# A bias that ScalarE writes into the PSUM bank ahead of the output product, in a two-layer graph network

## The chip, the cores and the metric

The kernel runs on one core of one Trainium2 chip. The metric is the device time of one execution in microseconds. Three runs of the kernel before gave 1458.96 to 1462.85, with a median of 1459.33.

## What is computed

There are 100,000 nodes with 64 features each and 25,000 edges with 64 features each, the edges being sorted by target.

```python
h = relu(layernorm(x))
# layer 0: softmax aggregation over the edges of a target, then an MLP with a batch norm
out = agg + h
x = x + relu(batchnorm(out @ W1)) @ W2
# layer 1
h = relu(layernorm(x))
neigh = segment_sum(h[src], dst) / count
x = x + relu(concat([h, neigh]) @ W + b)
```

The change concerns the last line: `W` is 128 x 64 and `b` has 64 elements. The upper half of `W` (`wa_blk` in the kernel, put twice on a diagonal of 128 x 128) multiplies `h`, and the lower half (`wb_blk`) multiplies `neigh`. Only the nodes that have edges, the targets, have a second term.

## The kernel before

**Passes.** The kernel walks the nodes twice and the edges several times. A node chunk has 2,048 rows (16 tiles of 64 columns on 128 partitions), and there are 49 of them. An edge chunk has 14 tiles, and there are 14 for the sources and 14 for the targets. First comes a node pass with a layer norm (`NODES` in `first_nodes` and `node_step`), which ends near 246 us. Edge work with messages, running maxima, sums and the statistics of the batch norm follows until about 660 us. The second node pass (`run(e, NODES, second, ...)`) takes from there to about 1128 us. The second edge pass (`run(e, SECONDS, second, ...)`) takes source and target chunks in turns and ends with scatters of the target rows that GpSimd issues (line 457). The last scatter is issued at 1448.6 us.

**One step of the second passes.** Each engine runs its own list of instructions, written out by hand, and meets the others at semaphores. A step of `second` works on three chunks at once: `now`, `ago` (one behind) and `old` (two behind). Each chunk is cut in two parts, u = 0 and u = 1, of 512 columns (384 for u = 1 of an edge chunk).

- TensorE's order in a step on nodes is `hidden_product(now, 0)` (line 813, 64-row products with W1), `first_product(ago, 1)` (line 851, products with W2), `turn_h1(old, 0)` and `turn_h1(old, 1)` (transposes, line 864), `hidden_product(now, 1)`, `out_product(old, 0)` (lines 877 to 884), `first_product(now, 0)` and `out_product(old, 1)`.
- ScalarE's order is `hidden(now, 0)` (line 1043, batch norm and relu of the hidden product), `copy_h1(old, 0)` and `copy_h1(old, 1)` (line 1050, the transposed h from PSUM to SBUF), `hidden(now, 1)`, `square2(ago)` (line 1056) and `root2(ago)` (line 1060). On edges it also has `copy_h(soon, 0)` and `copy_h(soon, 1)` (line 1036).
- VectorE's order is `first_residual(ago, 1)` (line 1445), `centre2(ago)` (lines 1450 and 1453), `final(old, 0)` (line 1478), `square_sum2(ago)` (line 1459), `first_residual(now, 0)`, `norm2(ago)` (lines 1463 and 1470) and `final(old, 1)`. On edges, `add_agg` (line 1423), the running sum `neighbours` (line 1485) and `mean` (line 1502) come in between.

**The bias before.** `out_product` opens its PSUM group with a bf16 product of a constant and the bias. `bias3` holds three bf16 parts of the bias, in rows 0, 32 and 64, and `ones3` is a 96 x 128 block of ones. The product has 96 rows and 512 (or 384) columns. VectorE makes `bias3` in nine operations (lines 1410 to 1414) just ahead of the second node pass, from a load that SyncE issues behind the edge stores of the pass before. The output banks are `ps_o` (bank 5) and, for u = 1 of a node chunk, `ps_t[1]` (bank 1). On edges both parts use `ps_o`.

```python
e.wait_ge(t1_copied, outs(ch) * 2 + (u + 1))
wait_past(e, fin_done, outs(ch) * 2 + (u - 1 if ch.part is NODES else u))
e.matmul(o_bank(ch, u)[:, 0:n * P], ones3[:, :], bias3[:, 0:n * P], start=True, stop=False, ...)
```

**Loads.** SyncE issues all plain loads and stores in one order of its own. `weights()` is the block of small loads that stands behind the loads of node chunks 0 and 1 of the first pass, and ahead of those of chunks 2, 3 and 4.

Of the kernel before, what the change touches and what calls it, by code (L numbers as in the profile page):

```python
# [27 lines left out]
BF16 = mybir.dt.bfloat16  # L28
I32 = mybir.dt.int32
U8 = mybir.dt.uint8  # L30
ALU = mybir.AluOpType
# [3 lines left out]
P = 128  # L35
# [67 lines left out]
def build(nc, x, src, dst, edge_attr, w_edge, w1, gamma, beta, w2, w_out, b_out, out):  # L103
# [43 lines left out]
    with ExitStack() as ctx:  # L147
        def sb(name, shape, dt=F32):
            return ctx.enter_context(nc.sbuf_tensor(name, shape, dt))

        def sem(name):
            return ctx.enter_context(nc.semaphore(name))
# [4 lines left out]
        def sem4(name):  # L157
# [9 lines left out]
        ones_row = sb("ones_row", [P, P], BF16)  # L167
        ones3 = sb("ones3", [96, P], BF16)
        bias3 = sb("bias3", [96, 8 * D], BF16)
        we_blk = sb("we_blk", [P, P])  # L170
# [44 lines left out]

        bias_part = sb("bias_part", [96, 8 * D], BF16)

# [6 lines left out]
        flt = [reg_m[:, (n + 3) * 2 * P:(n + 4) * 2 * P] for n in range(6)]  # L224
        bias_f = [reg_a[0:96, (8 + n) * BT * D:(8 + n) * BT * D + 8 * D] for n in range(2)]
        first_x = [reg_a[:, (n + 2) * BT * D:(n + 3) * BT * D] for n in range(4)]
# [29 lines left out]
                              "idx_made"))  # L256
        weights_in, bias_made, zeroed, agg_put = \
            (sem(n) for n in ("weights_in", "bias_made", "zeroed", "agg_put"))
        flipped, flags_made, border_set, same_put, same_in = \
# [31 lines left out]
        l_sum, l_centred, l_squared, l_ssq, l_std, l_rstd, l_h = \  # L291
            (sem(n) for n in ("l_sum", "l_centred", "l_squared", "l_ssq", "l_std", "l_rstd", "l_h"))
        t1_done, t1_copied, o_done, fin_done, hs_turned = \
            (sem(n) for n in ("t1_done", "t1_copied", "o_done", "fin_done", "hs_turned"))
# [3 lines left out]

        CONSTS = 28
        WEIGHTS = 11  # L300
# [68 lines left out]
        def _(e):  # L369
# [11 lines left out]

            for m in (ident, swap, flip, blocks, bias3, we_blk, wa_blk, wb_blk):
                note(e.memset(m[:, :], 0.0))
            for m in (ones_col, own_rows, ones_row, ones3):
                note(e.memset(m[:, :], 1.0))
# [80 lines left out]
        def _(e):  # L466
# [37 lines left out]
            def weights():  # L504
# [7 lines left out]
                e.dma_start(gamma_c, gamma.rearrange("(p o) -> p o", o=1)).then_inc(weights_in, 16)  # L512
                e.dma_start(beta_c, beta.rearrange("(p o) -> p o", o=1)).then_inc(weights_in, 16)

            def keep_flags():
# [104 lines left out]
            def dest_io(at):  # L620
# [4 lines left out]
                for c in range(4):  # L625
                    if at(1 - c) and at(2 - c) is None:
# [3 lines left out]


            e.dma_start(bias_f[0].rearrange("p (t d) -> p t d", d=D),
                        b_out.rearrange("(a t d) -> a t d", a=1, t=1).to_broadcast([96, 8, D]))\
                .then_inc(bias_in, 16)

# [62 lines left out]
        def _(e):  # L698
# [141 lines left out]
            e.transpose(ps_t[1][0:HT, 2 * P:2 * P + 2], carry_row[:, 0:HT], ident[0:2, 0:2]).then_inc(cnt_carried, 1)  # L840
            e.wait_ge(bn_ready, 1)


# [24 lines left out]
            def out_product(ch, u):  # L868

                j0, n = quads(ch)[u]  # L870
                if ch.part is NODES and isinstance(ch.c, int) and ch.c == 0:
                    e.wait_ge(bias_made, 3 * 3)
                if is_dest(ch):
                    e.wait_ge(mean_made, ch.w + 1)
                e.wait_ge(t1_copied, outs(ch) * 2 + (u + 1))
                wait_past(e, fin_done, outs(ch) * 2 + (u - 1 if ch.part is NODES else u))
                e.matmul(o_bank(ch, u)[:, 0:n * P], ones3[:, :], bias3[:, 0:n * P], start=True, stop=False,
                         skip_group_check=True)
                for j in range(n):
# [56 lines left out]
        def _(e):  # L936
# [109 lines left out]
            def copy_h1(ch, u):  # L1046
# [3 lines left out]
                e.activation(h1t[u][:, 0:n * P], ps_t1[u][:, 0:n * P], ACT.Copy).then_inc(t1_copied, 1)  # L1050

            def square2(ch):
                n = ch.tiles * D
                e.wait_ge(l_centred, ch.g + 1)
                wait_past(e, l_ssq, ch.g)
                e.activation(sq[:, 0:n], xc[ch.s][:, 0:n], ACT.Square).then_inc(l_squared, 1)  # L1056
# [6 lines left out]
            def second(at):  # L1063
                now, ago, old, soon = at(0), at(-1), at(-2), at(1)
                ahead = now and soon and now.part is not NODES
                if now:
                    hidden(now, 0)
                if old and not is_source(old):
                    copy_h1(old, 0)
                    copy_h1(old, 1)  # L1070
# [4 lines left out]
                if ago:  # L1075
                    square2(ago)
                if ahead:
                    copy_h(soon, 1)
                if ago:
                    root2(ago)  # L1080

            run(e, NODES, second, lag=2, lead=1, unroll=4)
            for u in range(2):
# [5 lines left out]
        def _(e):  # L1089
# [315 lines left out]

            e.wait_ge(bias_in, 16)
            low = 0
            for n, row in enumerate((0, 32, 64)):
                part = bias_part
                e.tensor_copy(part[:, :], bias_f[n % 2]).then_inc(bias_made, 1)  # L1410
                low += 1
                e.wait_ge(bias_made, low)
                e.tensor_copy(bias3[row:row + 1, :], part[row:row + 1, :]).then_inc(bias_made, 1)
                e.tensor_tensor(bias_f[1 - n % 2], bias_f[n % 2], part[:, :], ALU.subtract).then_inc(bias_made, 1)
                low += 2
                e.wait_ge(bias_made, low)


# [135 lines left out]
```

## Time and profile before

| | |
|---|---|
| median of three runs | 1459.33 us |
| the profiled execution | 1462.46 us |
| its span, first to last instruction | 1460.7 us |
| mean granted TensorE clock | 0.845 of full |
| TensorE busy | 1019.9 us (70%) |
| TensorE weight loads | 828.2 us (57%) |
| VectorE busy | 1181.7 us (81%) |
| ScalarE busy | 708.0 us (48%) |
| GpSimd busy | 994.0 us (68%) |

The profile records one execution, so sums are made against its own 1460.7 us span. In a timeline a row gives the start in us, the duration in us, the engine, the line of the kernel, the operation, what it writes and reads, and how many instructions the row merges. In brackets behind that stands the time that the engine was idle ahead of the row, and what ended the wait. PE is TensorE's matmuls, PEld its weight loads, DVE VectorE, ACT ScalarE, POOL GpSimd and SP SyncE. The ends of matmuls are modelled and overlap, so starts are the safer thing to subtract. An fp32 product shows as two instructions. A clock of 1.00 is 2.4 GHz and 0.50 is 1.2 GHz. A row of a stretch gives the stretch, its length, then the busy time of PE, PEld, DVE, ACT and POOL, each with its count of instructions. A row of a queue gives packets, MB and the share of the time of all 16 DMA engines, and a row of an issue ends in KB and us to landing.

### The profile page before, as it was taken

To read this page: it belongs to the slowest core of one execution; us is meant where nothing else is said; L and a number is where in the kernel's file an instruction comes from. 1 tells how busy PE (TensorE), PEld (TensorE's weight loads), DVE (VectorE), ACT (ScalarE), POOL (GpSimd) and SP (SyncE) were. 2 spreads that over 40 slices of the span, in tenths; PEclk is the share of its full clock that TensorE was granted. 3 is DMA by queue.
4 is the path that set the end of the run, shared out by engine and by line. 5 is a ranking of instruction groups with operands and counts; after the bars stand their busy time and mean duration, and the time that the engine had idled before them with its cause. 6 is when DMAs were issued, how large, how long until landed. Compare 5 with 4: busy or idle time off the path is not lost. (4 is left out here: it accounts for less than half of the span.)

```text
span 1460.7 us, 22809 instructions
## 1 busy us (share of the span) xinstructions
PE 1019.9 (70%) x6901; PEld 828.2 (57%) x6901; DVE 1181.7 (81%) x1329; ACT 708.0 (48%) x1643; POOL 994.0 (68%) x1054
## 2 busy tenths in 40 slices
PE   1766666774011113547999999999997999888972
PEld 1666655553011112445777777777776677776761
DVE  4999997888998888985788888888887587877780
ACT  2888886553244442112555555555553444445430
POOL 4777777677877777777777777777700076767675
PEclk9999999898555555555999999999999799999895
DMA  5888888996971113463466666666754445455420
GB/s 141 265 286 284 287 284 269 251 257 220 410 309 50 50 51 122 147 215 94 158 201 198 209 234 222 220 224 228 233 193 136 138 146 169 146 159 163 141 73 16
DMA packets 147790, 277.50 MB, mean 190 GB/s; under 512 B 51192, under 2 KB 81246, under 8 KB 147614
## 3 DMA queue, kind: packets, MB, share of 16 engines
q1 hardware_dynamic: 113022, 227.04, 46.2%
q0 software_dynamic: 34720, 49.90, 12.7%
q8 instruction: 20, 0.33, 0.1%
q14 instruction: 28, 0.23, 0.0%
HBM read 156.42 MB, written 121.97 MB: 191 GB/s over the span
## 5 line engine op out<-in xcount | busy, mean ns | idle before, releaser
L851 PEld LDWEIGHTS psum<-w_sb,yb 128*128 128x128 f32 x2352 | 285.5, 198 | 85.7 <-issue 77.3
L457 POOL DMA_INDIRECT out_dram<-reg_m,put_idx x196 | 196.7, 1003 | 189.1 <-issue 165.7
L851 PE MATMUL psum<-w_sb,yb 128*128 128x64 f32 x2352 | 298.1, 281 | 22.8 <-DVE x1b L1445 16.4
L1043 ACT ACTIVATE yb<-psum,vecs 128x1024 f32<-128x1024 f32 (+1 forms) x154 | 179.2, 1163 | 145.1 <-PE psum L813 144.3
L414 POOL DMA_INDIRECT gb<-in_x_dram,dst_idx x196 | 200.7, 1024 | 61.9 <-issue 61.9
L440 POOL DMA_INDIRECT agg_tab<-reg_m,put_idx x196 | 196.5, 1003 | 62.4 <-issue 62.4
L414 POOL DMA_INDIRECT gb<-in_x_dram,src_idx x196 | 185.5, 946 | 73.5 <-issue 59.4
L414 POOL DMA_INDIRECT gb<-agg_tab,src_idx x196 | 185.4, 946 | 60.9 <-issue 59.4
L716 PE MATMUL psum<-hb 128*128 128x129 f32 x784 | 104.4, 288 | 80.9 <-DVE hb L1171 80.8
L716 PEld LDWEIGHTS psum<-hb 128*128 128x128 f32 x784 | 95.0, 197 | 92.2 <-DVE hb L1171 80.3
L884 PE MATMUL psum<-wa_blk,h1t 128*128 128x128 f32 x980 | 145.1, 280 | 0.0
L783 PE MATMUL psum<-ident,yb 128*128 128x128 f32 x98 | 24.6, 429 | 168.3 <-DVE yb L1285 168.3
L884 PEld LDWEIGHTS psum<-wa_blk,h1t 128*128 128x128 f32 x980 | 137.9, 198 | 2.8
L813 PE MATMUL psum<-reg_a,w_dup 64*128 64x512 f32 x392 | 115.4, 666 | 3.2 <-ACT yb L1043 3.2
L783 PEld LDWEIGHTS psum<-ident,yb 128*128 128x128 f32 x98 | 19.0, 223 | 173.2 <-DVE yb L1285 120.4
L945 ACT ACTIVATE sq<-xc 128x64 f32<-128x64 f32 x392 | 94.3, 241 | 35.9 <-DVE xc L1138 35.1
L1459 DVE TENSOR_REDUCE st<-sq 128x16 f32<-128x1024 f32 (+1 forms) x77 | 89.7, 1165 | 26.5 <-ACT sq L1056 26.5
L1050 ACT ACTIVATE h1t<-psum 128x512 f32<-128x512 f32 x126 | 67.7, 583 | 84.7 <-PE psum L864 84.6
L1445 DVE TENSOR_TENSOR reg_a<-psum,reg_a 128x512 f32<-128x512 f32 x98 | 67.3, 687 | 39.2 <-PE psum L851 39.1
L1171 DVE SCALAR_TENSOR_TENSOR hb<-xc,psum 128x1024 f32<-128x1024 f32 (+1 forms) x77 | 90.2, 1171 | 9.2 <-DVE psum L1150 2.8
L1470 DVE SCALAR_TENSOR_TENSOR hb<-xc,psum 128x1024 f32<-128x1024 f32 (+1 forms) x77 | 90.3, 1173 | 8.8 <-DVE psum L1463 2.8
L1056 ACT ACTIVATE sq<-xc 128x1024 f32<-128x1024 f32 (+1 forms) x77 | 78.2, 1015 | 14.0 <-DVE xc L1453 10.4
(189 smaller groups left out, 2103.6 us busy)
## 6 DMA issues: line engine op xcount, KB each, us to landing
reg_a<-in_x_dram SPq DMA_DIRECT2D x98, 512.0 KB
ht_node<-reg_m SPq DMA_DIRECT2D x49, 512.0 KB, 3.3
reg_a<-ht_node SPq DMA_DIRECT2D x49, 512.0 KB
agg_tab<-zeros SPq DMA_DIRECT2D x50, 500.0 KB, 9.3
out_dram<-reg_a SPq DMA_DIRECT2D x48, 512.0 KB, 3.1
xb<-x_src SPq DMA_DIRECT2D x28, 448.0 KB, 4.3
xb<-x_dst SPq DMA_DIRECT2D x28, 448.0 KB, 3.9
x_src<-gb POOLq DMA_DIRECT2D x14, 448.0 KB
```

Of the source, the lines that this page charges most:

```text
L414: e.indirect_dma_start(gb[c % 2][:, t * D:(t + 1) * D], None, table, bass.IndirectOffsetOnAxis(ap=idx[:, tile_cols(c, t)], axis=0),).then_ ...
L440: e.indirect_dma_start(agg_tab, bass.IndirectOffsetOnAxis(ap=put_idx[:, tile_cols(c, t)], axis=0), reg_m[:, c * W + t * D:c * W + (t + 1) ...
L457: e.indirect_dma_start(out, bass.IndirectOffsetOnAxis(ap=put_idx[:, tile_cols(c, t)], axis=0), dest_x1[c % 4][:, t * D:(t + 1) * D], None, ...
L716: e.matmul(ps_g[:, 0:P + 1], hb[ch.s][:, j, 0:P], hb[ch.s][:, j, :], start=(first and j == 0), stop=False, skip_group_check=True)
L813: mm = e.matmul(ps_z[:, a, 0:n * P], w1_dup[a * D:(a + 1) * D, :], h[a * D:(a + 1) * D, :], start=True, stop=True)
L851: mm = e.matmul(w_bank(ch, u)[:, (2 * j + a) * D:(2 * j + a + 1) * D], yb[u][:, (a * 4 + j) * P:(a * 4 + j + 1) * P], w2_sb[:, :], start=T ...
L884: mm = e.matmul(o, h1t[u][:, j * P:(j + 1) * P], wa_blk[:, :], start=False, stop=(j == n - 1), skip_group_check=True)
L945: e.activation(sq[:, t * D:(t + 1) * D], xc[ch.s][:, t * D:(t + 1) * D], ACT.Square, accum_out=st[ch.s][:, 1, t:t + 1])
L1043: e.activation(yb[u][:, :].rearrange("p (a q) -> p a q", a=2)[:, :, 0:n * P], ps_z[:, :, 0:n * P], ACT.Relu, bias=shift_c, scale=scale_c). ...
L1171: e.scalar_tensor_tensor(out=hb[ch.s][:, 0:ch.pairs, 0:P], in0=pair_rows(xc[ch.s], ch), scalar=0.0, in1=across(ch, ps_rstd), op0=ALU.max, ...
L1459: e.tensor_reduce(st[ch.s][:, 1, 0:ch.tiles], tile_rows(sq, ch), AX.X, ALU.add).then_inc(l_ssq, 1)
L1470: e.scalar_tensor_tensor(out=hb[ch.s][:, 0:ch.pairs, 0:P], in0=pair_rows(xc[ch.s], ch), scalar=0.0, in1=across(ch, ps_rstd2), op0=ALU.max, ...
```

## The change

ScalarE gets a new step, `set_bias`, that copies the bias from SBUF into the output bank in fp32. `out_product` then waits for that copy and adds its products to what is in the bank. The two banks are opened once, ahead of the second node pass, by an identity product with the bias. The load of the bias moves from the end of the target pass into `weights()`, takes 128 partitions instead of 96, and VectorE's nine operations go. VectorE waits for the stores of h at that place.

```diff
 (sync, in weights())
+                e.dma_start(bias_sb[:, :].rearrange("p (t d) -> p t d", d=D),
+                            b_out.rearrange("(a t d) -> a t d", a=1, t=1).to_broadcast([P, 8, D]))\
+                    .then_inc(bias_in, 16)
 (sync, behind the target pass)
-            e.dma_start(bias_f[0].rearrange("p (t d) -> p t d", d=D),
-                        b_out.rearrange("(a t d) -> a t d", a=1, t=1).to_broadcast([96, 8, D]))\
-                .then_inc(bias_in, 16)
 (tensor, ahead of the second node pass)
             e.wait_ge(bn_ready, 1)
+            e.wait_ge(bias_in, 16)
+            e.wait_ge(cnt_step, 8)
+            for bank in (ps_o, ps_t[1]):
+                mm = e.matmul(bank[:, :], ident[:, :], bias_sb[:, :], start=True, stop=True)
+            mm.then_inc(o_opened, 1)
 (tensor, out_product)
-                if ch.part is NODES and isinstance(ch.c, int) and ch.c == 0:
-                    e.wait_ge(bias_made, 3 * 3)
                 e.wait_ge(t1_copied, outs(ch) * 2 + (u + 1))
-                wait_past(e, fin_done, outs(ch) * 2 + (u - 1 if ch.part is NODES else u))
-                e.matmul(o_bank(ch, u)[:, 0:n * P], ones3[:, :], bias3[:, 0:n * P], start=True, stop=False,
-                         skip_group_check=True)
+                e.wait_ge(bias_set, outs(ch) * 2 + (u + 1))
 (scalar)
+            def set_bias(ch, u):
+                n = quads(ch)[u][1]
+                wait_past(e, fin_done, outs(ch) * 2 + (u - 1 if ch.part is NODES else u))
+                e.activation(o_bank(ch, u)[:, 0:n * P], bias_sb[:, 0:n * P], ACT.Copy).then_inc(bias_set, 1)
                 if now:
                     hidden(now, 0)
                 if old and not is_source(old):
+                    set_bias(old, 0)
+                    if old.part is NODES:
+                        set_bias(old, 1)
                     copy_h1(old, 0)
                     copy_h1(old, 1)
                 if ahead:
                     copy_h(soon, 0)
                 if now:
                     hidden(now, 1)
                 if ago:
                     square2(ago)
+                if old and is_dest(old):
+                    set_bias(old, 1)
                 if ahead:
                     copy_h(soon, 1)
                 if ago:
                     root2(ago)
+            e.wait_ge(o_opened, 1)
             run(e, NODES, second, lag=2, lead=1, unroll=4)
 (vector)
-            e.wait_ge(bias_in, 16)
-            (three rounds of cast to bf16, copy of one row, and subtraction)
+            for s in range(2):
+                e.wait_ge(h_out[s], 16 * EC)
 (gpsimd)
-            two memsets, of bias3 and ones3
```

## Rows read from the trace of the kernel before

**Rows 1.** Stretches: busy us per engine (instructions), PEclk, DMA share, GB/s.
```profile
60.00:80.00 20.00, 13.93 (x117) 12.74 (x115) 19.32 (x24) 16.28 (x85) 15.39 (x17) 1.00 0.86 284
...
1040.00:1060.00 20.00, 20.00 (x145) 15.43 (x143) 17.15 (x22) 10.02 (x13) 15.43 (x17) 1.00 0.70 236
...
1240.00:1260.00 20.00, 17.83 (x133) 14.26 (x134) 16.66 (x20) 9.81 (x15) 14.33 (x15) 1.00 0.52 167
...
1280.00:1300.00 20.00, 18.28 (x117) 14.39 (x116) 14.21 (x19) 8.24 (x12) 12.52 (x13) 0.83 0.39 119
```

**Rows 2.** Timeline of two periods of the second node pass.
```profile
999.67 1.08 ACT L1050 ACTIVATE h1t<-psum 128x512 f32<-128x512 f32 x2 [1.16 <-PE psum L864]
...
1006.10 2.00 PE L851 MATMUL psum<-w_sb,yb 128*128 128x64 f32 x16
...
1006.29 1.20 ACT L1043 ACTIVATE yb<-psum,vecs 128x1024 f32<-128x1024 f32 x1 [1.17 <-PE psum L813]
...
1006.92 0.68 DVE L1478 SCALAR_TENSOR_TENSOR reg_a<-psum,reg_a 128x512 f32<-128x512 f32 x1
...
1007.93 1.05 PE L864 MATMUL psum<-ident,hb 128*128 128x128 f32 x8
...
1008.13 0.69 DVE L1445 TENSOR_TENSOR reg_a<-psum,reg_a 128x512 f32<-128x512 f32 x1 [0.53 <-PE psum L851]
...
1008.66 1.09 ACT L1050 ACTIVATE h1t<-psum 128x512 f32<-128x512 f32 x2 [1.16 <-PE psum L864]
...
1008.91 1.13 PE L813 MATMUL psum<-reg_a,w_dup 64*128 64x512 f32 x4
...
1009.97 0.39 PE L877 MATMUL psum<-bias,ones 96*128 96x512 bf16 x1
...
1010.20 1.06 PE L884 MATMUL psum<-wa_blk,h1t 128*128 128x128 f32 x8
...
1011.09 1.90 PE L851 MATMUL psum<-w_sb,yb 128*128 128x64 f32 x16
...
1012.82 0.38 PE L877 MATMUL psum<-bias,ones 96*128 96x512 bf16 x1
...
1013.04 1.05 PE L884 MATMUL psum<-wa_blk,h1t 128*128 128x128 f32 x8
```

**Rows 3.** Timeline of one edge pair, from one final to the next pair's.
```profile
1249.35 0.69 DVE L1478 SCALAR_TENSOR_TENSOR reg_m<-psum,reg_m 128x512 f32<-128x512 f32 x1 [1.05 <-PE psum L884]
...
1266.77 0.39 PE L877 MATMUL psum<-bias,ones 96*128 96x512 bf16 x1
...
1268.98 0.69 DVE L1478 SCALAR_TENSOR_TENSOR reg_m<-psum,reg_m 128x512 f32<-128x512 f32 x1 [1.05 <-PE psum L884]
```

**Rows 4.** Timeline of GpSimd: first scatter of the first two edge chunks.
```profile
1171.72 1.01 POOL L457 DMA_INDIRECT out_dram<-reg_m,put_idx  x1 [107.94 <-issue]
...
1190.12 0.97 POOL L457 DMA_INDIRECT out_dram<-reg_m,put_idx  x1 [0.30 <-issue]
```

**Rows 5.** Timeline at the start of the second node pass.
```profile
661.01 1.20 ACT L1043 ACTIVATE yb<-psum,vecs 128x1024 f32<-128x1024 f32 x1 [0.81 <-DVE vecs L1389]
...
662.36 2.08 PE L813 MATMUL psum<-reg_a,w_dup 64*128 64x512 f32 x4 [3.16 <-ACT yb L1043]
...
670.45 0.50 DVE L1410 CAST bias_part<-reg_a 96x512 bf16<-96x512 f32 x1 [6.29 <-DMA reg_a<-in_L_gnn_b_dram]
...
676.12 3.64 PE L851 MATMUL psum<-w_sb,yb 128*128 128x64 f32 x16 [6.07 <-DVE reg_a L1445]
```

**Rows 6.** ScalarE group by form: busy us, mean ns of one, idle before.
```profile
L947 ACT ACTIVATE sq<-xc 128x512 f32<-128x512 f32 x49 | 30.1, 614 | 0.0
```

**Rows 7.** Bias load landing; queue q1, 662 to 664; VectorE third chunk.
```profile
reg_a<-in_L_gnn_b_dram SPq DMA_DIRECT2D x1, 192.0 KB, 13.1
...
q1 hardware_dynamic: 181, 0.05, 8.5%
...
31.58 1.22 DVE L1133 TENSOR_REDUCE psum<-reg_a 128x16 f32<-128x1024 f32 x1
```

More of the change, by code:

```diff
@@ L167, in build @@
         ones_row = sb("ones_row", [P, P], BF16)
-        ones3 = sb("ones3", [96, P], BF16)
-        bias3 = sb("bias3", [96, 8 * D], BF16)
+        bias_sb = sb("bias_sb", [P, 8 * D])
         we_blk = sb("we_blk", [P, P])
@@ L214, in build @@
         st = [sb(f"st{s}", [P, 4, BT]) for s in range(2)]
-        bias_part = sb("bias_part", [96, 8 * D], BF16)
         ea = hin
@@ L224, in build @@
         flt = [reg_m[:, (n + 3) * 2 * P:(n + 4) * 2 * P] for n in range(6)]
-        bias_f = [reg_a[0:96, (8 + n) * BT * D:(8 + n) * BT * D + 8 * D] for n in range(2)]
         first_x = [reg_a[:, (n + 2) * BT * D:(n + 3) * BT * D] for n in range(4)]
@@ L256, in build @@
                               "idx_made"))
-        weights_in, bias_made, zeroed, agg_put = \
-            (sem(n) for n in ("weights_in", "bias_made", "zeroed", "agg_put"))
+        weights_in, bias_set, zeroed, agg_put = \
+            (sem(n) for n in ("weights_in", "bias_set", "zeroed", "agg_put"))
         flipped, flags_made, border_set, same_put, same_in = \
@@ L292, in build @@
             (sem(n) for n in ("l_sum", "l_centred", "l_squared", "l_ssq", "l_std", "l_rstd", "l_h"))
+        o_opened = sem("o_opened")
         t1_done, t1_copied, o_done, fin_done, hs_turned = \
@@ L297, in build @@
         block = ctx.enter_context(nc.Block())
-        CONSTS = 28
+        CONSTS = 26
         WEIGHTS = 11
@@ L380, in diagonal @@
                                      pattern=[[step, P]], channel_multiplier=1))
-            for m in (ident, swap, flip, blocks, bias3, we_blk, wa_blk, wb_blk):
+            for m in (ident, swap, flip, blocks, we_blk, wa_blk, wb_blk):
                 note(e.memset(m[:, :], 0.0))
-            for m in (ones_col, own_rows, ones_row, ones3):
+            for m in (ones_col, own_rows, ones_row):
                 note(e.memset(m[:, :], 1.0))
@@ L1404, in _ @@
             e.reciprocal(inv_count[0:HT, :, :], inv_count[0:HT, :, :]).then_inc(inv_made, 1)
-            e.wait_ge(bias_in, 16)
[L1407 to L1416, printed above, removed]
+            for s in range(2):
+                e.wait_ge(h_out[s], 16 * EC)
             def add_agg(ch):
```

## The prediction

> **What bounds the kernel now.** I began with the page's chain of waits. It ends in GpSimd's scatters at line 457 and says little more, since those wait for the chunks that the other engines finish. So I cut the span into stretches [rows 1]. The reader is to see which engine never rests. In the first node pass VectorE works 19.3 of 20 us and TensorE 13.9. In the second node pass TensorE works all 20.00 us, at full clock, and VectorE 17.2; this holds in each stretch from 700 to 1100 us. In the second edge pass neither is full: TensorE has 17.8 and VectorE 16.7 where the clock is full, and in four stretches of 20 us the clock falls to 0.83.
>
> Next comes the timeline inside the second node pass [rows 2]. The period of a chunk is 1008.66 - 999.67 = 8.99 us. TensorE's groups follow each other with no gap, and VectorE waits for TensorE once in a period, 0.53 us ahead of `first_residual(ago, 1)`. TensorE bounds this pass, and VectorE could not do better than 8.99 - 0.53 = 8.46 us. ScalarE has 10.0 to 11.4 of 20 us of work.
>
> On edges, the period of a pair (one source and one target chunk) is 1268.98 - 1249.35 = 19.63 us at full clock [rows 3]. There TensorE and VectorE hand the chain to each other. From the add ahead of `turn_h(soon, 0)` on, TensorE runs without a gap through both output products and up to the second half of the next first product, and VectorE waits 1.05 us for the first of them. GpSimd needs 1190.12 - 1171.72 = 18.40 us for the 14 scatters of a pair [rows 4]. That is below 19.63, so it follows the chunks and isn't the bound.
>
> **The change, part by part.**
>
> *The bias product goes, in the node pass.* The product at u = 0 starts at 1009.97 and the next group at 1010.20: 0.23 us. At u = 1 it is 1012.82 to 1013.04: 0.22 us [rows 2]. Not all of the first comes back. What follows a `hidden_product` must load its first fp32 weights, and the bias product now covers that. The same 16 products of line 851 take 1.83 us start to start behind a `hidden_product` (1006.10 to 1007.93) and 1.73 us behind the output product (1011.09 to 1012.82), so the uncovered load costs 0.10 us [rows 2]. This makes 0.13 + 0.22 = 0.35 us a chunk, and a period of 8.64. The upper bound is 0.45 us, with the load hidden still. The lower bound is 0, if the loads alone set the pace. I take 0.35, since the starts show it directly. Over 49 chunks: -17 us, with bounds of 0 and -22. At 8.64 us VectorE keeps 0.18 us of rest, so TensorE stays the bound.
>
> The Trainium skill ("TensorE: Matmul & The Clock Gate", Part 2, back-to-back issue gap) gives about N/2.4 + 2.5 ns for a product, and lets weight loads be pulled ahead of running products. By that both products of 512 columns would give back 216 ns each, 0.43 us a chunk and 21 us in all; by the rows above it is 17.
>
> *ScalarE gets two copies per node chunk.* The trace has no ScalarE copy from SBUF to PSUM of this size. The nearest is 128x512 from SBUF to SBUF at 614 ns [rows 6], and two copies in a row take 1.08 us [rows 2], so I take 1.1 us for the pair. They stand between `hidden(now, 0)`, which ends at 1007.49, and `copy_h1(old, 0)` at 1008.66, ahead of which ScalarE idles 1.16 us waiting for transposes [rows 2]. The second copy needs `final` of the chunk before, which VectorE has done at 1007.60, about when the second copy could start. So they fit, and cost nothing. In the shorter period VectorE stands some 0.35 us later against TensorE, and the second copy would start near 1007.95 of this picture and be done by 1008.6. Behind it wait `copy_h1`, then the output product. `copy_h1(old, 0)` would be through at 1009.26 and is needed at 1009.97: 0.7 us of cover. If a copy took 0.7 us more than I think, TensorE would begin to wait.
>
> *On edges.* Two products per pair go, one of 512 columns behind a `hidden_product` (0.13 by the same reasoning) and one of 384 (0.22 x 384/512 = 0.16): 0.29 us a pair. TensorE is on the chain there [rows 3], so 14 pairs give -4 us, with bounds of 0 (VectorE takes over) and -5.3 (no uncovered load). The new wait is at u = 1: `final(old, 0)` frees the bank at about 1269.67 - 0.13, ScalarE copies for 0.5 us, and TensorE wants the bank only after 16 products of line 851, 1.8 us behind the output product's end at about 1268.9. This leaves some 0.4 us. Behind `set_bias(old, 1)` stand `copy_h(soon, 1)`, which is wanted a step later, and `root2`, which waits for VectorE's sum anyway. No cost.
>
> *The start of the second node pass.* VectorE now idles 6.29 us for the bias load and then works nine operations, and TensorE stands 6.07 us ahead of its product at 676.12 [rows 5]. All of that goes. In its place stand two identity products, four passes of 512 columns. The nearest row is four passes at half clock in 2.08 us [rows 5]. ScalarE's `hidden` at 661.01 waits for them, so everything behind starts 2.1 us later. Sum: 6.07 - 2.1 = -4.0 us, with bounds of -1.9 (the identity products take twice as long) and -7 (the clock, 0.50 here, rises earlier because TensorE no longer stops).
>
> *The bias load moves* into `weights()`, ahead of the loads of node chunks 2, 3 and 4, and has 1,024 pieces of 256 B instead of 768. This is the part that can bite. Before, it took 13.1 us to land. While it was all that queue q1 carried, the queue moved 181 packets in 2 us at 8.5% of 16 engines, which is little more than one engine [rows 7]. At some 90 packets a us, 1,024 packets need 11.4 us, so one engine is taken from about 21 to 33 us. The parts of node chunk 2 that go through that engine land behind it, near 34 to 36 us, and VectorE wants the chunk at 31.58 [rows 7]. That pass is VectorE's [rows 1], so what is late stays late. I take +3 us. The bounds are 0 (the parts go by another way, or the load is spread) and +9 (the engine's backlog isn't worked off for several chunks, as the DMA share there is 0.86).
>
> *The rest.* Two memsets of GpSimd are off the path. VectorE's wait for the stores of h is over by then: the last was issued at 655 us and such a store takes 3.8.
>
> *The sum* against the profiled execution: +3 - 4 - 17 - 4 = -22 us, a span of 1438.7 instead of 1460.7. That execution took 1462.46, which is 3.1 above the median of 1459.33, and I take the difference off the median: 1437.
>
> **The rivals.**
>
> *A. The bias product was nearly free*, since weight loads set TensorE's pace. Weight loads are busy 15.4 of 20 us against 20.00 [rows 1], and the starts around the product are 0.22 us apart, which speaks against it. It would leave +3 - 4 - 2: 1456. Chance 4%.
>
> *B. The early load costs its upper bound*, 9 us instead of 3. For it: one engine carries it and the queue is at 0.86. Against it: chunk 3 is wanted only 4.4 us after chunk 2, so a delay of one isn't paid again. 1443. Chance 16%.
>
> *C. ScalarE is late*: copies into a bank take 1.2 us, or VectorE's `final` comes later than I think. Then `copy_h1` starts 1.2 us later, 0.5 us beyond its cover, and TensorE waits 0.5 a chunk where it saved 0.35: 49 x 0.15 = +7, and on edges 0.5 a pair more. About 1466. It decides from 0.7 us of lateness on. Against it: rows of ScalarE from PSUM and from SBUF differ by 20 ns. Chance 4%.
>
> *D. TensorE's clock falls in the node pass*, which ends on the slower side. The dense bf16 products go, and TensorE may get short gaps. At 1.2 GHz a chunk would take about 17.3 us, 8.6 more, so three of 49 chunks at half clock eat up the whole gain and six make it 1463. Against it: the first node pass holds 1.00 with TensorE busy 13.9 of 20 us [rows 1]. Chance 5%. The Trainium skill (same page, Part 1) says that activity releases the clock and idling lowers it, and (Part 4) that transposes don't count as TensorE being busy; by that the fallen clock would need less real work than before. The trace's first node pass, with many transposes and full clock, doesn't bear it out.
>
> **How the numbers follow.** The forecast, 1437, has 71%. Its own range is 1429 to 1445: the dips of the clock on edges cost up to 3.4 us each (0.17 of 20 us), and there may be two more or fewer of them than four. For the whole range I go down to 1427 (product at 0.45, clock rising early, load free: -22 - 5 - 7 = -34 gives 1425, and not all of it at once) and up to 1450, which takes in rival B with two more dips. What this kernel can tell from no change is about 0.3%, 4.4 us. Faster: forecast and B, and half of A, 0.89. Same: half of A and part of C and D, 0.04. Slower: 0.07.
>
> **What would show it.** Node period of 8.6 us, TensorE still at 20.00 of 20; `set_bias` of about 0.6 us each in ScalarE's gap, with TensorE never waiting for it; product at 676.12 about 4 us earlier against the end of the target pass; edge pairs of 19.3 us at full clock; VectorE waiting some us for the load of node chunk 2 or 3 near 32 us, with all behind it shifted. The prediction is wrong if the node period stays at 8.9, if TensorE waits for ScalarE, or if the clock shows 0.50 between 700 and 1100 us.

## The result

Eight runs of the changed kernel took 1447.51 to 1455.06 us, with a median of 1451.59. Eight of the kernel before took 1455.25 to 1465.48, with a median of 1459.14. The ratio is 0.9941, with a 95% interval of 0.9917 to 0.9964. The change gains 7.6 us, 0.6%. The forecast of 1437 and its range up to 1450 are missed.

| | before | after |
|---|---|---|
| the profiled execution | 1462.46 us | 1454.93 us |
| its span | 1460.7 us | 1453.2 us |
| TensorE busy | 1019.9 us | 1006.7 us |
| VectorE busy | 1181.7 us | 1175.6 us |
| ScalarE busy | 708.0 us | 771.3 us |
| mean granted clock | 0.845 | 0.849 |

**The second node pass after.** The stretch of the changed kernel that answers to the second node pass in [rows 1]:

```profile
1040.00:1060.00 20.00, 20.00 (x151) 16.07 (x151) 17.32 (x22) 14.28 (x21) 15.24 (x17) 1.00 0.64 218
```

And the timeline of the same pass, from one `final(old, 0)` to the next, that answers to [rows 2]:

```profile
1001.04 0.68 DVE L1478 SCALAR_TENSOR_TENSOR reg_a<-psum,reg_a 128x512 f32<-128x512 f32 x1
...
1002.32 1.22 DVE L1459 TENSOR_REDUCE st<-sq 128x16 f32<-128x1024 f32 x1 [0.60 <-ACT sq L1060]
...
1002.47 1.11 PE L882 MATMUL psum<-wa_blk,h1t 128*128 128x128 f32 x8
...
1003.51 1.13 PE L810 MATMUL psum<-reg_a,w_dup 64*128 64x512 f32 x4
...
1004.57 2.00 PE L853 MATMUL psum<-w_sb,yb 128*128 128x64 f32 x16
...
1005.57 0.68 DVE L1478 SCALAR_TENSOR_TENSOR reg_a<-psum,reg_a 128x512 f32<-128x512 f32 x1
...
1005.87 1.11 ACT L1054 ACTIVATE psum<-bias_sb 128x512 f32<-128x512 f32 x2
...
1006.40 1.04 PE L866 MATMUL psum<-ident,hb 128*128 128x128 f32 x8
...
1006.61 0.69 DVE L1445 TENSOR_TENSOR reg_a<-psum,reg_a 128x512 f32<-128x512 f32 x1 [0.35 <-PE psum L853]
...
1007.05 1.08 ACT L1048 ACTIVATE h1t<-psum 128x512 f32<-128x512 f32 x2
...
1007.38 1.13 PE L810 MATMUL psum<-reg_a,w_dup 64*128 64x512 f32 x4
...
1008.43 1.16 PE L882 MATMUL psum<-wa_blk,h1t 128*128 128x128 f32 x8
...
1009.43 1.90 PE L853 MATMUL psum<-w_sb,yb 128*128 128x64 f32 x16
...
1009.74 0.68 DVE L1478 SCALAR_TENSOR_TENSOR reg_a<-psum,reg_a 128x512 f32<-128x512 f32 x1
```

TensorE is still at 20.00 of 20 us. `final(old, 0)` comes at 1001.04 and again at 1009.74, a period of 8.70 us; over 40 chunks the mean is 8.69, against 8.99 before. The output product now follows the hidden product directly. From 1007.38 to 1009.43 the two take 2.05 us, where they took 2.18 with the bias product between them. At u = 1, 1002.47 to 1003.51 is 1.04 us. Before, the bias product and the group took 1.21, from 1012.82 [rows 2] to the next hidden product, which is this row of the kernel before:

```profile
1014.03 1.13 PE L813 MATMUL psum<-reg_a,w_dup 64*128 64x512 f32 x4
```

ScalarE writes both banks from 1005.87 on, between `hidden` and `copy_h1`, in 1.11 us, and `copy_h1` starts right behind them. Its group's row is this (busy us, mean ns of one, idle before):

```profile
L1054 ACT ACTIVATE psum<-bias_sb 128x512 f32<-128x512 f32 x112 | 62.8, 591 | 3.5 <-DVE reg_a L1478 3.5
```

**The first node pass after.** VectorE's timeline, the two chunks whose load it waits for before 60 us:

```profile
36.99 1.23 DVE L1143 TENSOR_REDUCE psum<-reg_a 128x16 f32<-128x1024 f32 x1 [5.39 <-DMA reg_a<-in_x_dram]
...
52.68 1.23 DVE L1143 TENSOR_REDUCE psum<-reg_a 128x16 f32<-128x1024 f32 x1 [6.90 <-DMA reg_a<-in_x_dram]
```

SyncE's timeline in the same time. The second number is how long SyncE was held in issuing:

```profile
19.33 0.43 SPq L512 DMA_DIRECT2D bias_sb<-in_L_gnn_b_dram  x1
19.81 1.05 SPq L496 DMA_DIRECT2D reg_a<-in_x_dram  x2
21.79 10.34 SPq L519 DMA_DIRECT2D same_tab<-goes_on  x2
40.44 1.10 SPq L523 DMA_DIRECT2D same<-same_tab  x2
41.96 0.39 SPq L496 DMA_DIRECT2D reg_a<-in_x_dram  x1
```

The queue from 24 to 26 us (packets, MB, share of 16 engines), the sizes of the packets in the same 2 us, and the bias load from issue to landing (KB, us), which answer to [rows 7]:

```profile
q1 hardware_dynamic: 147, 0.04, 6.9%
...
DMA packets 147, 0.04 MB, mean 19 GB/s; under 512 B 147, under 2 KB 147, under 8 KB 147
...
bias_sb<-in_L_gnn_b_dram SPq DMA_DIRECT2D x1, 256.0 KB, 16.3
```

VectorE stands 5.39 us for node chunk 2 and reduces it at 36.99 instead of 31.58 [rows 7]. It then stands 6.90 us more for chunk 4 and reduces that at 52.68 instead of 40.43. Over the whole pass, VectorE's idle time for these loads is 15.8 us, where it was 1.7. The load of chunk 4 was issued at 41.96 us, because SyncE itself was held for 10.34 us in issuing the flags' small stores, which took 0.77 us before, and had to wait for those stores until 40.44. Meanwhile the queue moves 147 packets in 2 us at 6.9% of 16 engines, all of them under 512 B.

The loads of node chunks 2 and 3 were issued at 19.81 us, yet from 21 to 32 us no packet of 512 B or more moves. In the kernel before the two loads were issued at 19.34, and this is its traffic from 21 to 23 us:

```profile
DMA packets 212, 0.80 MB, mean 401 GB/s; under 512 B 16, under 2 KB 16, under 8 KB 212
```

So it isn't only some parts of chunk 2 that stand behind the small pieces, but all of it, and chunk 3 with it.

**The start of the second node pass after**, to be held against [rows 5]:

```profile
671.93 3.78 PE L842 MATMUL psum<-bias_sb,ident 128*128 128x512 f32 x4 [1.86 <-DVE vecs L1399]
...
675.79 1.21 ACT L1041 ACTIVATE yb<-psum,vecs 128x1024 f32<-128x1024 f32 x1 [4.70 <-PE psum L842]
...
677.14 2.08 PE L810 MATMUL psum<-reg_a,w_dup 64*128 64x512 f32 x4 [1.44 <-ACT yb L1041]
...
682.96 0.69 DVE L1445 TENSOR_TENSOR reg_a<-psum,reg_a 128x512 f32<-128x512 f32 x1 [7.90 <-PE psum L853]
...
684.77 1.54 PE L853 MATMUL psum<-w_sb,yb 128*128 128x64 f32 x6
```

The fp32 opening takes 3.78 us at half clock, and ScalarE's first `hidden` stands 4.70 us for it. TensorE no longer stops ahead of the second product with W2. Counted from the last sum of the target pass, that product starts 19.88 us later (684.77 - 664.89), where it was 22.23 (676.12 - 653.89).

**Where the time went**, by marks in the two profiled executions. The last sum of the target pass starts at 653.89 before and 664.89 after: +11.0 us. The first residual of the second node pass comes at 675.28 and 682.96, so that -3.3 us are gained in between. The last `final` of the node pass comes at 1127.94 and 1122.78: -12.8. The last `final` of the edges comes at 1433.02 and 1425.44: -2.4. The sum is -7.5 us, and the spans differ by 7.5.

### The profile page after: what moved, and what is told of

The parts are those of the page before. It is cut to its first block and busy times, and to the rows that moved or that the text cites. A ratio compares the mean times of both kernels' runs of the same rounds, so it can differ in the third digit from the quotient of the medians.

```text
span 1453.2 us, 22712 instructions
## 1 busy us (share of the span) xinstructions
PE 1006.7 (69%) x6779; PEld 817.2 (56%) x6779; DVE 1175.6 (81%) x1320; ACT 771.3 (53%) x1769; POOL 991.6 (68%) x1052
## 5 line engine op out<-in xcount | busy, mean ns | idle before, releaser
L853 PE MATMUL psum<-w_sb,yb 128*128 128x64 f32 x2352 | 297.5, 281 | 16.3 <-DVE x1b L1445 15.6
L882 PE MATMUL psum<-wa_blk,h1t 128*128 128x128 f32 x980 | 153.1, 288 | 0.2 <-ACT h1t L1048 0.2
L882 PEld LDWEIGHTS psum<-wa_blk,h1t 128*128 128x128 f32 x980 | 129.2, 197 | 37.1 <-ACT h1t L1048 35.6
L1445 DVE TENSOR_TENSOR reg_a<-psum,reg_a 128x512 f32<-128x512 f32 x98 | 67.3, 687 | 36.3 <-PE psum L853 36.2
L945 ACT ACTIVATE sq<-xc 128x512 f32<-128x512 f32 (+1 forms) x77 | 56.7, 736 | 54.4 <-DVE xc L1148 54.4
```

The lines of the kernel that those rows point to most:

```text
L853: mm = e.matmul(w_bank(ch, u)[:, (2 * j + a) * D:(2 * j + a + 1) * D], yb[u][:, (a * 4 + j) * P:(a * 4 + j + 1) * P], w2_sb[:, :], start=T ...
L882: mm = e.matmul(o, h1t[u][:, j * P:(j + 1) * P], wa_blk[:, :], start=False, stop=(j == n - 1), skip_group_check=True)
```

## The experiments

By the marks, the early load was the term that failed; that had to be shown, and its price explained. Against it stood three others: that ScalarE's copies hold TensorE up, that the product had hardly cost anything, and that the new opening with fp32 identity products eats up what the removed stall gives. Within the price of the load two readings stood side by side: the queue alone is late, or SyncE is held up as well.

Each kernel was timed in turns with the kernel before on the same chip, and each ratio is to the kernel before there. Its median was 1458.9 us beside four of the kernels (the early load alone, the load behind the zeroing stores, the small load with the bf16 opening, no copies) and 1458.0 beside four others. The two kernels with the load behind the flags and with eight loads ran once each, beside one execution of the kernel before.

**The early load alone, on the kernel before.**

```diff
 (weights(), kernel before)
+                e.dma_start(bias_x[:, :].rearrange("p (t d) -> p t d", d=D),
+                            b_out.rearrange("(a t d) -> a t d", a=1, t=1).to_broadcast([P, 8, D]))\
+                    .then_inc(bias_early, 16)
 (vector, ahead of the wait for the old load)
+            e.wait_ge(bias_early, 16)
```

> The kernel before, with one thing added: the broadcast load of the bias (128 partitions, 1,024 pieces of 256 B, into a buffer that nothing uses) stands at the end of weights() as in the changed kernel. Theory 1: the early load itself costs what the changed kernel lost in its first node pass, where VectorE waited 5.39 us for node chunk 2 and 6.90 us for chunk 4. Then VectorE reduces chunk 4 about 12 us later than before (52 instead of 40.4 us), the target pass ends 11 us later and the time is about 1470. Theory 2: the stalls came from something else in the change or are an accident of one execution. Then the time stays at 1459.

Measured: 1467.7 us (1463.66 to 1477.73), a ratio of 1.007 (1.0043 to 1.0098). VectorE's waits in its first node pass are those of the changed kernel:

```profile
37.28 1.23 DVE L1137 TENSOR_REDUCE psum<-reg_a 128x16 f32<-128x1024 f32 x1 [5.24 <-DMA reg_a<-in_x_dram]
...
52.90 1.23 DVE L1137 TENSOR_REDUCE psum<-reg_a 128x16 f32<-128x1024 f32 x1 [6.83 <-DMA reg_a<-in_x_dram]
```

The load costs 8.8 us by itself, with an interval of 6.3 to 14.3; its price is not an accident of one execution. By the profiled executions the last sum of the target pass starts 8.9 us later than before (662.75 against 653.89).

**The load moved to where the queue rests.**

```diff
 (changed kernel)
-                e.dma_start(bias_sb ...)            # in weights()
             with e.Fori(0, ZEROS) as i:
                 zero(i)
+            e.dma_start(bias_sb[:, :].rearrange("p (t d) -> p t d", d=D),
+                        b_out.rearrange("(a t d) -> a t d", a=1, t=1).to_broadcast([P, 8, D]))\
+                .then_inc(bias_in, 16)
```

> The changed kernel, with the same load of the bias moved out of weights() to the place behind the zeroing stores, ahead of the target pass, where the queue rests for over 100 us. Theory 1 (the early load costs 11 us by the end of the target pass): 1451.6 - 11 = 1440.6, with no wait of VectorE for node chunks 2 and 4. Theory 2 (ScalarE's copies or the node pass lose the forecast gain): 1451.

Measured: 1439.47 us (1431.88 to 1442.31), a ratio of 0.9849 (0.982 to 0.9877). Node chunks 2 and 4 are reduced at 31.54 and 40.39, with no wait, and the last sum of the target pass starts at 652.38. One moved load gives 12 us.

**One place further back in the same pass.** In this kernel the load stands behind `keep_flags()`, ahead of the load of node chunk 4.

```diff
                 if at(-3) and at(-4) is None:
                     keep_flags()
+                if isinstance(at(0).c if at(0) else None, int) and at(0) and at(0).c == 3:
+                    load_bias()                     # and no longer in weights()
```

> The changed kernel, with its 1,024-piece load of the bias one place further back in the first node pass: behind the two small stores and the broadcasts of the flags, ahead of node chunk 4's load. Theory 1 (one DMA engine is taken for 12 us in a pass that uses the engines at 0.86, wherever the load stands there): chunk 3 is on time at 36.0, but VectorE waits for chunk 4 or 5, and the pass ends some 12 us late as in the changed kernel. Theory 2 (the second wait of the changed kernel, 6.90 us for chunk 4, is owed to SyncE, which was held for 10.34 us in issuing the flags behind the bias load and so issued chunk 4's load 15.7 us late): with the flags ahead of the load that isn't there, and the pass ends 5 to 6 us late only.

Measured, in one execution: 1438.44 us beside 1456.4 for the kernel before. SyncE's timeline in it:

```profile
21.75 0.77 SPq L516 DMA_DIRECT2D same_tab<-goes_on  x2
24.70 1.10 SPq L520 DMA_DIRECT2D same<-same_tab  x2
25.84 0.59 SPq L524 DMA_DIRECT2D bias_sb<-in_L_gnn_b_dram  x1
26.84 1.32 SPq L496 DMA_DIRECT2D reg_a<-in_x_dram  x1
```

And VectorE's only long wait for a load in that pass, at chunk 4:

```profile
46.78 1.23 DVE L1147 TENSOR_REDUCE psum<-reg_a 128x16 f32<-128x1024 f32 x1 [6.38 <-DMA reg_a<-in_x_dram]
```

SyncE issues the flags in 0.77 us and chunk 4's load at 26.84. There is one wait of 6.38 us in place of two that sum to 12.29, and chunk 48 is reduced at 243.94 us: 5.6 later than before (238.31), where the changed kernel is 13.8 later (252.07). By the last sum of the target pass the delay is 2.9 us (656.79 against 653.89), where the changed kernel has 11.0. So in these two profiled executions the larger part of the price was SyncE held up behind the load, 8.1 of 13.8 us at chunk 48. The queue's own lateness is the rest. This takes it that the queue's part is the same one place further back; the first waits, 5.39 us for chunk 2 and here 6.38 for chunk 4, are near each other.

**The same pieces in eight loads.**

```diff
 (weights(), changed kernel, in place of the one load)
+                for t in range(8):
+                    e.dma_start(bias_sb[:, t * D:(t + 1) * D],
+                                b_out.rearrange("(a d) -> a d", a=1).to_broadcast([P, D])).then_inc(bias_in, 16)
```

> The changed kernel, with the bias loaded at the same place by eight loads of 128 pieces each, 1,024 pieces in all. If the price comes from all pieces of one load going through one DMA engine by the load's shape, and the shape of the small load is spread better (it landed in 4.7 us): waits of VectorE for chunk 2 of 0 to 2 us and a pass that ends at most 3 us late. If 1,024 pieces cost what they cost: the same waits of 5.4 and 6.9 us.

Measured, in one execution: 1453.02 us beside 1456.4. The waits are 5.43 and 6.72 us, and chunk 48 is reduced at 252.20. The queue still moves few packets at little more than a sixteenth of the engines (24 to 28 us, packets, MB, share):

```profile
q1 hardware_dynamic: 353, 0.08, 7.9%
```

1,024 pieces cost the same as one load or as eight, and splitting the load doesn't spread them.

**A small load in its place.** 128 pieces are fetched, and VectorE spreads them ahead of the target pass.

```diff
 (weights(), changed kernel, in place of the load of 1,024 pieces)
+                e.dma_start(bias_one[:, :], b_out.rearrange("(a d) -> a d", a=1).to_broadcast([P, D]))\
+                    .then_inc(bias_in, 16)
 (vector, ahead of the target pass)
+            e.tensor_copy(bias_sb[:, :].rearrange("p (t d) -> p t d", d=D),
+                          bias_one[:, :].unsqueeze(1).to_broadcast([P, 8, D])).then_inc(bias_wide, 1)
```

> The changed kernel with the small early load alone (128 pieces, spread by one VectorE copy of about 0.7 us ahead of the target pass); the fp32 opening stays. Theory (pieces hold one DMA engine up; the opening costs its 3.8 us apart): no wait for node chunks 2 and 4, the time 0.7 us above x2_load_behind_zeros, 1440, and 4 us above x4_small_load_early_open. If the load's price were its place and not its pieces: about 1451.

Measured: 1440.01 us (1430.69 to 1441.82), a ratio of 0.9866 (0.9832 to 0.9901). Chunks 2 and 4 are reduced at 31.45 and 40.30. At the same place, an eighth of the pieces costs nothing. It is an eighth of the bytes too, 32 KB instead of 256. But the loads of x in the changed kernel bring 512 KB each and land after 6.0 us in the median, against 16.3 for the bias, so the bytes alone don't explain the price.

**An opening in bf16, ahead of the batch norm**, with the small load and with the moved load. The copies overwrite the banks before each use, so the opening needn't hold the bias.

```diff
-            e.wait_ge(bn_ready, 1)
+            e.wait_ge(stat, 5)
             e.wait_ge(cnt_step, 8)
             for bank in (ps_o, ps_t[1]):
-                mm = e.matmul(bank[:, :], ident[:, :], bias_sb[:, :], start=True, stop=True)
+                for j in range(4):
+                    mm = e.matmul(bank[:, j * P:(j + 1) * P], ones_row[:, :], ones_row[:, :],
+                                  start=(j == 0), stop=(j == 3), skip_group_check=True)
             mm.then_inc(o_opened, 1)
+            e.wait_ge(bn_ready, 1)
 (scalar, ahead of the node pass: a wait for the bias is added)
```

> The changed kernel with two repairs. The early load fetches 64 values to each of 128 partitions (128 pieces instead of 1,024) and VectorE spreads them to 512 columns ahead of the target pass. The banks are opened by eight bf16 products of ones, before the batch norm is ready, instead of by two fp32 identity products behind it, which took 3.78 us and held ScalarE up. If the number of pieces is what holds up one DMA engine: no wait for node chunks 2 and 4, 10 us less. If the opening is on the path: 3.9 us less, ScalarE's first hidden step right behind the batch norm. Together about 1437.5. If the load's price hangs on its being a broadcast, whatever its pieces, then about 1447.

> x2_load_behind_zeros with the early bf16 opening. If the fp32 opening holds ScalarE's first hidden step up by 3.8 us: that much less than x2_load_behind_zeros, 1435.5, and the first residual of the node pass some 3.8 us earlier behind the end of the target pass. If the opening lies beside other work: no difference.

Measured: 1434.83 us (1428.22 to 1441.85) with the small load, a ratio of 0.9832 (0.98 to 0.9865), and 1439.3 us (1436.02 to 1442.06) with the moved load, a ratio of 0.9868 (0.9839 to 0.9898). The opening in the first of the two:

```profile
658.76 1.01 PE L843 MATMUL psum<-ones_row 128*128 128x128 bf16 x8 [0.92 <-DVE passed L1398]
...
659.86 1.21 ACT L1044 ACTIVATE yb<-psum,vecs 128x1024 f32<-128x1024 f32 x1 [0.98 <-PE psum L843]
...
667.02 0.69 DVE L1452 TENSOR_TENSOR reg_a<-psum,reg_a 128x512 f32<-128x512 f32 x1 [4.18 <-PE psum L856]
```

It takes 1.01 us instead of 3.78. From the last sum of the target pass to the first residual there are 14.34 us with the small load and 14.17 with the moved load, against 18.12 in the moved load's kernel with the fp32 opening. That much is as expected. But the kernel with the small load and the fp32 opening has its last sum at 651.89 and its first residual here:

```profile
667.07 0.69 DVE L1449 TENSOR_TENSOR reg_a<-psum,reg_a 128x512 f32<-128x512 f32 x1 [4.91 <-PE psum L854]
```

That is 15.18 us, so in this pair the profiled executions show 0.84 us only. Its clock had come up to 1.00 by 662 us, where the other three stood at 0.50 (see the last section). The times don't show the step alike either. With the small load the ratio goes from 0.9866 to 0.9832, with the moved load from 0.9849 to 0.9868. The intervals overlap in both pairs, so what this step is worth in time isn't settled.

**No copies at all.** This kernel has the small load and the bf16 opening, and neither copies nor bias product, so that its results lack the second layer's bias.

```diff
 (the kernel with the small load and the bf16 opening)
-                    set_bias(old, 0)  ...  set_bias(old, 1)
-                e.wait_ge(bias_set, outs(ch) * 2 + (u + 1))
+                wait_past(e, fin_done, outs(ch) * 2 + (u - 1 if ch.part is NODES else u))
+                ... start=(j == 0) on the first product of a group
```

> As x4_small_load_early_open, but the second layer's bias is left out altogether: no ScalarE copies into the banks, no waits for them, and the first product of a group opens it. Theory 1: the copies cost nothing, since they lie in ScalarE's gap, and the node period of 8.69 us is TensorE's own. Then period and time are those of x4_small_load_early_open within 2 us. Theory 2: the copies hold TensorE up by the 0.06 us by which the period missed 8.64, or more on edges. Then it is 3 us faster or more.

Measured: 1439.18 us (1437.62 to 1440.94). The node period is 8.69 us here as in the kernel with copies, and the pair of edge chunks takes 19.4 us at full clock in both. ScalarE's copies cost nothing. The 4 us by which this kernel was slower than the one with copies are not of this step: in its profiled execution six of 13 edge pairs took longer than the usual 19.4 us (three near 21.9, three near 20.1), and in the other's only one did (21.7). The changed kernel, which has the copies, shows the same six (three near 21.9, three near 20.1), so they don't come from leaving the copies out.

**The bias product doubled, on the kernel before.**

```diff
                 e.matmul(o_bank(ch, u)[:, 0:n * P], ones3[:, :], bias3[:, 0:n * P], start=True, stop=False, ...)
+                e.matmul(o_bank(ch, u)[:, 0:n * P], ones3[:, :], bias3[:, 0:n * P], start=True, stop=False, ...)
```

> The kernel before, with each bias product issued twice (the second opens the group again, so the result is that of before). If a product costs its own stream of columns once weights are hidden, the node period grows by two times 0.22 to 9.42 us and the edge pair by 0.22 + 0.16 to 20.0: 21 + 5 = 26 us more, 1485. If the node period is set by weight loads, as rival A had it, it stays near 9.0.

Measured: 1485.82 us (1479.24 to 1489.37), a ratio of 1.0174 (1.0133 to 1.0215). The node period is 9.42 us and the edge pair 20.01. TensorE's timeline at u = 0:

```profile
1004.56 1.13 PE L813 MATMUL psum<-reg_a,w_dup 64*128 64x512 f32 x4
1005.62 0.39 PE L877 MATMUL psum<-bias,ones 96*128 96x512 bf16 x1
1005.85 0.38 PE L879 MATMUL psum<-bias,ones 96*128 96x512 bf16 x1
1006.06 1.06 PE L886 MATMUL psum<-wa_blk,h1t 128*128 128x128 f32 x8
1006.96 1.90 PE L851 MATMUL psum<-w_sb,yb 128*128 128x64 f32 x16
```

The starts of the two bias products and of the group behind them are 0.23 and 0.21 us apart. A chunk has two of each, so adding one costs (9.417 - 8.987) / 2 = 0.215 us, and taking the only one away gives back (8.987 - 8.695) / 2 = 0.146.

**The load moved, on the kernel before.** VectorE also waits for the stores of h, as in the changed kernel. All else is that of before.

```diff
 (kernel before; bias_f in buffers of its own)
             with e.Fori(0, ZEROS) as i:
                 zero(i)
+            e.dma_start(bias_f[0] ...).then_inc(bias_in, 16)      # from behind run(e, DESTS, dest_io, ...)
```

> The kernel before with one part of the change alone: the bias is loaded early, but to the place behind the zeroing stores and into a buffer of its own, and still opens each group by a bf16 product. VectorE's nine operations stay. If the wait for the load is what TensorE's 6.07 us of standing at the start of the node pass came from: VectorE begins them at 664.2 and ends at 669.0, TensorE doesn't stand, 6 us less: 1453. The rest of x4's gain over before, some 18 us, then belongs to the dropped products.

Measured: 1455.69 us (1453.68 to 1459.39), a ratio of 0.9986 (0.9967 to 1.0004), which takes in no change. The start of the node pass in it:

```profile
663.18 0.36 DVE L1413 CAST bias_part<-bias_x 96x512 bf16<-96x512 f32 x1
...
667.47 0.69 DVE L1448 TENSOR_TENSOR reg_a<-psum,reg_a 128x512 f32<-128x512 f32 x1
...
669.07 3.67 PE L852 MATMUL psum<-w_sb,yb 128*128 128x64 f32 x16
```

VectorE no longer waits. TensorE's second product with W2 comes 16.0 us behind the last sum of the target pass, against 22.2 before. Of these 6.2 us the median shows 2.3. In the profiled execution the way from the node pass to the first `final` of the edges took 43.9 us against 39.8, so 4.1 us were lost again there. Over the profiled executions of all twelve kernels, that stretch took 36.3 to 44.1 us, with no order by kernel, so I take it for scatter, but that is argued and not shown; what moves it wasn't tried.

## Why the prediction missed

**The early load: the step that failed.** The prediction saw that 256 B pieces would move at the pace of about one DMA engine and make chunk 2 late. It put the price at +3 us with a bound of +9. It is +11.0 us by the end of the target pass, and 8.8 us in the time of the kernel that has it alone. In the profiled executions the last sum of the target pass comes at 662.75 to 664.89 in the three kernels with 1,024 pieces in `weights()`, and at 650.88 to 653.89 in the eight with 128 pieces there or none in that pass. Had the load cost 3 us, the change would have come out near 1443.6, inside the range.

Two steps of the term failed. First, the prediction let only the parts of chunk 2 wait that go through the one engine. The traffic shows the whole queue standing: nothing but small packets from 21 to 32 us, and chunk 2 landing at about 37. So the wait for it was 5.39 us instead of 3 or 4. The share of 6.9% adds up to about one engine's time, but which engines carried the pieces, and why the rest of the queue stood, stays open. The length of it could have been read better, too: [rows 7] have 13.1 us to landing for 768 pieces, which gives 17.5 for 1,024 as an estimate by their number. 16.3 was measured, where the prediction went by the packets' rate and took 11.4.

Second, and larger, the prediction looked only at the DMA queue and not at the engine that issues: SyncE's next work, the flags' stores and the wait for them, stood behind the same load, and node chunk 4's load behind that. "chunk 3 is wanted only 4.4 us after chunk 2, so a delay of one isn't paid again" was the sentence that went wrong. Chunk 3 cost no wait of its own, but chunk 4 did. The run with the load behind the flags shows this part: with it gone, the first pass ends 5.6 us late and not 13.8. The runs with the load elsewhere, or with an eighth of the pieces, show the whole: 1439.5 and 1440.0.

**The start of the node pass** was forecast at -4 us and gave -3.3 up to the first residual. By the product with W2 that the prediction named as its sign it is -2.4 (19.88 for 22.23), which is the stall of 6.07 less the opening's 3.78. The stall went as told. The opening was priced at 2.1 us from the hidden product's four passes at half clock, and took 3.78. Those are 64-row products, which the kernel issues in pairs, on rows 0 to 63 and 64 to 127; four instructions of theirs take 2.08 us, 0.5 each. An instruction of 128 rows and 512 columns takes 0.94. That the two halves run side by side would explain the factor, but no run tests it. The prediction's own bound, that the identity products take twice as long, is what came.

**The bias product** was forecast at 0.35 us a chunk and gave 0.29. The price for u = 0, less the uncovered weight load, was right (0.13 forecast, 0.13 measured). At u = 1, 0.17 came back and not 0.22, since the group behind takes 1.04 us start to start without the bias product and 0.99 with it (1013.04 to 1014.03). Over the pass this is -12.8 us for -17, or -13.8 counted from the product with W2, where 49 x 0.29 is 14.2. The rule that a product of 512 columns is worth 216 ns (the Trainium skill, "TensorE: Matmul & The Clock Gate", Part 2) is borne out where weights are covered, by the doubled product at 0.215 us, and overstates what removing the only one gives, 0.146.

**The edges** gave 0.24 us a pair at full clock (19.40 for 19.64), forecast 0.29, and -2.4 us in all for -4. 14 x 0.24 would be 3.4; the rest isn't told apart from the pairs that ran at a lower clock, of which both executions have some.

**ScalarE's copies** were forecast free, at 1.1 us for two. They take 1.11 us, fit the gap, and the kernel without them has the same period. Rival C is out.

**The rivals.** B came true: at its bound by the 8.8 us of the early load alone, beyond it by the 11.0 of the marks. A is out: the doubled product costs its columns. D didn't come: the clock is 1.00 in each 20 us stretch of the second node pass from 720 to 1100 us. Its sum was off by its own figures: with 8.6 us a chunk at half clock, three chunks would give 1437 + 26 = 1463 and six 1489, not 1463. And the first node pass says little about whether transposes count as work: from 60 to 80 us the kernel before has 40 transposes there, busy 5.2 us, but 77 other products as well, busy 9.8 us.

**The sum.** The load was 8 us over its term, the start 0.7 short, the node chunks 4.2 and the edges 1.6. Together that is 14.5 us, and 1437 + 14.5 = 1451.5. That this meets the median of 1451.59 so closely is in part luck, since the terms come from one profiled execution each, and the eight runs lie between 1447.51 and 1455.06. All the errors have one sign, and the range had room for the load's bound or for smaller gains, but not for both.

## What to carry to other kernels

Here, a load that fetches one short row many times over was priced by its pieces rather than by its bytes, as far as these runs tell, and the price fell on whatever stood behind it, both in the queue and in the order of the engine that issues. Fetch the row once per partition and spread it on chip, or put the load where the queue rests. When a product is removed from an engine that is the bound, look at what its neighbours' weight loads hid behind it. Doubling an operation and taking it away needn't give the same figure: here it was 0.215 us and 0.146.

The version with the small load and the bf16 opening is the fastest that was run: 1434.83 us, 1.7% faster than before. Against the moved load with the fp32 opening (1439.47) the difference lies within the scatter.

## What the runs showed of the hardware

**Small pieces hold a whole queue.** In the changed kernel the 1,024 pieces of 256 B moved at 72 to 84 packets a us (22 to 32 us, in stretches of 2 us), at 6.8 to 7.8% of 16 engines, and at 88 a us and 7.9% when they came as eight loads. As one load they landed in 16.2 to 22.3 us in the five kernels that have it, wherever it stood. In the changed kernel the 512 KB loads issued behind them in the same queue moved nothing from 21 to 32 us. 128 pieces landed in 4.3 to 5.0 us.

**The issuing engine can be held by its queue.** SyncE took 10.34 us for an issue of two small stores behind such a load, 10.19 in the kernel before with the load added, 7.88 behind the eight loads, and 0.77 us without.

**The clock at the start of a pass** came up at different times with nearly the same work. The stretches from 660 and 680 us (columns as in [rows 1]) of the kernel with the small load and the fp32 opening:

```profile
660.00:680.00 20.00, 16.21 (x86) 11.20 (x85) 9.13 (x11) 8.29 (x9) 15.13 (x17) 0.84 0.25 81
680.00:700.00 20.00, 20.00 (x140) 15.56 (x138) 16.55 (x20) 12.68 (x18) 14.54 (x15) 0.94 0.35 118
```

And the same of the one with the moved load and the fp32 opening:

```profile
660.00:680.00 20.00, 18.57 (x58) 11.28 (x56) 6.33 (x9) 5.48 (x5) 15.43 (x16) 0.50 0.19 56
680.00:700.00 20.00, 20.00 (x104) 14.99 (x103) 12.40 (x15) 9.86 (x15) 15.13 (x17) 0.69 0.24 77
```

TensorE is busy 16.21 of 20 us with a granted clock of 0.84 in the first, and 18.57 with 0.50 in the second, in their stretches from 660 us. What decides it isn't known from these runs.
